# A selective-scan layer with routed experts: most of a softplus and one product moved from VectorE to GpSimd and ScalarE

## The chip, the cores and the metric

One core of a Trainium2 chip runs the whole program in one launch. The metric is the time of one execution in microseconds, lower is better. All data are float32.

## The reference, cut to what matters

The input is 2 sequences of 2048 rows of 128 numbers. A Mamba layer comes first, then a layer that sends each row to one of 8 small two-layer networks. The change touches the Mamba layer alone:

```python
xn = layer_norm(x, ln_g, ln_b);  xz = xn @ in_proj_w          # 128 -> 2 x 256
u, z = (xz[..., :Din], xz[..., Din:])                          # Din = 256
u = jax.nn.silu(depthwise_causal_conv(u, conv_w, conv_b))
dbc = u @ x_proj_w                                             # dt (8), B (16), C (16)
delta = jax.nn.softplus(dt @ dt_proj_w + dt_proj_b)
dA  = jnp.exp(delta[..., None] * A)                            # N = 16 states per channel
dBu = delta[..., None] * Bm[:, :, None, :] * u[..., None]
h = dA_t * h + dBu_t;  y = jnp.einsum('bdn,bn->bd', h, C_t)    # for each t in turn
out = ((y + u * D) * jax.nn.silu(z)) @ out_proj_w
```

softplus(v) is computed as relu(v) + log(1 + e) with e = exp(-|v|). Since 1 + e is rounded, a correction is added: with p = fl(1 + e), the logarithm used is log(p) + (e - (p - 1)).

## The kernel before, in words

The 4096 rows are cut into 8 chunks of 512 columns (time runs along the free axis). The function `mamba_layer` writes out one program for each engine, and its function `walk` runs `body(f, ...)` for the chunks f = 0 to 7: chunk 0 by itself, chunks 1 to 5 in a loop of the engine, chunks 6 and 7 by themselves. Beside the scans of chunk f each body prepares chunk f+1 (`second`), finishes chunk f-1 (`finish`), and normalises and projects chunk f+2 (`first`).

A chunk has 32 tiles k = 0 to 31 of 128 partitions x 512 columns: 8 groups (`gr`) of 4 tiles each. A group holds 32 channels, and a tile holds 4 of the 16 states of each. What happens to a tile:

- TensorE spreads w = delta*u of the group over the partitions (`spread_w`, L735, once a group).
- VectorE multiplies that by B (`mul`, L424) and scans along time (`scan`, L436). It works in pairs: two multiplies, two scans.
- ScalarE makes dA for the scan (`exp_tile`, L594) into a ring `da` of 8 tiles. So exp_tile(k) waits for scan k-8, and scan k waits for exp_tile(k).
- GpSimd saves the last column of a group's four tiles (`carry`, L339), then multiplies each tile by C in place in a ring `h` of 16 tiles (L348, "h*C" below). It begins a group when its four scans are done.
- TensorE sums the states of two groups (a "pair" of 8 tiles, `sum_states`, L746 and L753) when their h*C is done. Scan k with k divisible by 8 waits for the sum of the pair 16 tiles earlier, since it overwrites those tiles.

The softplus of chunk f+1 runs within body f. ScalarE makes |v| and relu(v) after tile 8 (`softplus_parts`), and after tile 18 e, 1+e and log(1+e) (`softplus_logs`, L563 to L571). Then, in the chunks 0 to 5, it loads the silu table and makes silu of u and z of chunk f+2 (L535, L542), where z waits for TensorE's `project_z` (L706), which stands in TensorE's order behind the sum of the first pair. The exponential table is loaded again (L529), and the tiles from 19 on follow. VectorE computes (p - 1) - log before tile 18 (`log1p_error`, L398). GpSimd, before group 4, computes e - that and adds relu (`softplus_sum`, L329, L331), which gives delta. VectorE computes w = delta*u before tile 26 (`delta_u`, L404), and the gate by silu(z) stands behind it (L412). SyncE replicates delta by 32 DMAs (`delta_replicate`, L258) once it is there. `delta`, `e`, `relu`, `ln` exist once; `w` twice, by the parity of the chunk.

The whole order within an engine is written out by hand; semaphores join the engines.

Of the kernel before, what the change touches and what calls it, by code (L numbers as in the profile page):

```python
# [13 lines left out]
def mamba_layer(nc, x, in_proj_w, conv_w, conv_b, x_proj_w, dt_proj_w, dt_proj_b, A_log, D, out_proj_w,  # L14
# [27 lines left out]
    with ExitStack() as ctx:  # L42
        def sb(name, shape):
            return ctx.enter_context(nc.sbuf_tensor(name, shape, F32))
# [26 lines left out]
        started = sb("started", [P, 1])  # L71
# [84 lines left out]
        d1_done = sem("d1_done")  # L156
        one_plus_ready = sem("one_plus_ready")
# [129 lines left out]
        def _(pool):  # L287
# [22 lines left out]
            g.memset(started[:, :], 0.0).then_inc(consts_ready, 1)  # L310
# [14 lines left out]
            def softplus_sum(n):  # L325

                flat = delta[:, :, :]
                pool.wait_ge(g_ready, n + 1)
                g.tensor_tensor(flat, e[:, :, :], flat, ALU.subtract).then_inc(d1_done, 1)  # L329
                pool.wait_ge(d1_done, n + 1)  # L330
                g.tensor_tensor(flat, flat, relu[:, :, :], ALU.add).then_inc(delta_ready, 1)  # L331

            def body(f, first, second, finish):
                for gr in range(G):
                    if gr == 4 and second:
                        softplus_sum(f + 1)
                    pool.wait_ge(scan_done, K * f + J * gr + J)
                    at0 = (J * gr) % H_RING
                    g.tensor_copy(carry[:, at(slot(f) + 1, 1), J * gr:J * gr + J].rearrange("p o k -> p (o k)"),  # L339
                                  h[:, at0:at0 + J, C - 1]).then_inc(carry_saved, J)  # L340
                    pool.wait_ge(consts_ready, 1)
                    pool.wait_ge(carry_saved, K * f + J * gr + J)
                    if gr == 0:
                        pool.wait_ge(bcrep_landed, 64 * f + 64)
                    for j in range(J):
                        hk = h[:, at0 + j, :]
                        c_rep = bc_rep[:, at(f % 2, 1), J + j, :].rearrange("p o t -> p (o t)")
                        g.tensor_tensor(hk, hk, c_rep, ALU.mult).then_inc(hc_done, 1)  # L348
# [3 lines left out]
        def _(dve):  # L352
# [41 lines left out]
            def log1p_error(n):  # L394

                dve.wait_ge(one_plus_ready, n + 1)
                dve.wait_ge(ln_ready, n + 1)
                v.scalar_tensor_tensor(out=delta[:, :, :], in0=delta[:, :, :], scalar=1.0, in1=ln[:, :, :],  # L398
                                       op0=ALU.subtract, op1=ALU.subtract).then_inc(g_ready, 1)

            def delta_u(n):
                dve.wait_ge(delta_ready, n + 1)
                dve.wait_ge(u_ready, 2 * n + 2)
                v.tensor_tensor(w[:, at(n % 2, 1), :, :].rearrange("p o h t -> p (o h) t"), delta[:, :, :],  # L404
                                u[:, at(n % UZ, 1), :, :].rearrange("p o h t -> p (o h) t"), ALU.mult).then_inc(w_ready, 1)
# [42 lines left out]
            log1p_error(0)  # L448
# [5 lines left out]
            delta_u(0)  # L454
# [8 lines left out]
            def body(f, first, second, finish):  # L463
                for k in range(0, K, 2):
                    if second and k == 18:
                        log1p_error(f + 1)
                    if finish and k == 10:
                        gate(f - 1, 1)
                    if second and k == 26:
                        delta_u(f + 1)  # L470
# [18 lines left out]
        def _(act):  # L489
# [71 lines left out]
            def softplus_logs(n):  # L561
# [9 lines left out]
                a.activation(ln[:, :, :], e[:, :, :], ACT.Ln, bias=1.0).then_inc(ln_ready, 1)  # L571
# [67 lines left out]
            def body(f, first, second, finish):  # L639
                for k in range(K):  # L640
# [9 lines left out]
                    if second and k == 18:  # L650
                        softplus_logs(f + 1)
# [4 lines left out]
                    if first and k == 18:  # L656
# [5 lines left out]
                    if second and k == 18:  # L662
                        to_exp()
# [774 lines left out]
```

## Time and profile before

| | us |
|---|---|
| runs of the kernel | 704.73, 705.13, 705.14 (median 705.13) |
| the profiled execution, its own time | 704.62 |
| its span, from the first to the last instruction | 702.9 |
| set-up and chunk 0's own preparation | 0 to 49.74 |
| 8 chunks | 49.74 to 539.5 |
| end of the Mamba layer | 539.5 to 554.9 |
| routing and experts | 554.9 to 702.9 |

| engine | busy us, share of the span |
|---|---|
| VectorE (DVE) | 599.1 (85%) |
| GpSimd (POOL) | 486.9 (69%) |
| TensorE (PE) | 483.1 (69%) |
| ScalarE (ACT) | 379.7 (54%) |

The share of an engine is a mean over stages with different limits. In the 8 chunks VectorE is busy without a gap; behind 554.9 no engine is.

### The profile page before, as it was taken

To read this page: it belongs to the slowest core of one execution; us is meant where nothing else is said; L and a number is where in the kernel's file an instruction comes from. 1 tells how busy PE (TensorE), PEld (TensorE's weight loads), DVE (VectorE), ACT (ScalarE), POOL (GpSimd) and SP (SyncE) were. 2 spreads that over 40 slices of the span, in tenths; PEclk is the share of its full clock that TensorE was granted. 3 is DMA by queue.
4 is the path that set the end of the run, shared out by engine and by line. 5 is a ranking of instruction groups with operands and counts; after the bars stand their busy time and mean duration, and the time that the engine had idled before them with its cause. 6 is when DMAs were issued, how large, how long until landed. Compare 5 with 4: busy or idle time off the path is not lost. (4 is left out here: it accounts for less than half of the span.)

```text
span 702.9 us, 9101 instructions
## 1 busy us (share of the span) xinstructions
PE 483.1 (69%) x1999; PEld 237.5 (34%) x1999; DVE 599.1 (85%) x990; ACT 379.7 (54%) x653; POOL 486.9 (69%) x460
## 2 busy tenths in 40 slices
PE   0888659756883976688396764858884713888774
PEld 0333113222331322233122311422451402878773
DVE  3379999999999999999999999999999393656553
ACT  1577846664684666468466636753553101655552
POOL 5505877696777769677776977777677353577774
PEclk9998769996996999699699877887798755999998
DMA  7074533313603431360344147133402198887760
GB/s 176 18 155 99 97 89 81 75 34 86 123 0 86 80 77 33 86 123 0 82 82 78 30 104 209 21 83 101 177 1 120 42 306 245 302 303 263 276 232 19
DMA packets 45964, 80.69 MB, mean 115 GB/s; under 512 B 9005, under 2 KB 18545, under 8 KB 45680
## 3 DMA queue, kind: packets, MB, share of 16 engines
q1 hardware_dynamic: 41408, 74.67, 39.8%
q0 software_dynamic: 2496, 4.76, 2.7%
q10 hardware_dynamic: 2032, 0.95, 0.7%
q8 instruction: 9, 0.15, 0.1%
q14 instruction: 19, 0.16, 0.1%
HBM read 31.46 MB, written 9.45 MB: 58 GB/s over the span
## 5 line engine op out<-in xcount | busy, mean ns | idle before, releaser
L348 POOL TENSOR_TENSOR h<-h,bc_rep 128x512 f32<-128x512 f32 x256 | 330.7, 1325 | 10.7 <-POOL carry L339 2.8
L436 DVE TENSOR_TENSOR_SCAN h<-da,carry,dbu 128x512 f32<-128x512 f32 x256 | 312.7, 1263 | 0.6 <-PE y_ps L753 0.6
L594 ACT ACTIVATE da<-delta_rep,a_rep 128x512 f32<-128x512 f32 x256 | 175.2, 717 | 132.9 <-DVE h L436 132.2
L424 DVE TENSOR_TENSOR dbu<-w_ps,bc_rep 128x512 f32<-128x512 f32 x256 | 163.1, 683 | 0.0
L735 PE MATMUL w_ps<-w,spread 128*128 (+1 forms) x128 | 85.6, 756 | 103.6 <-DVE dbu L424 102.9
L753 PE MATMUL y_ps<-h,gather 128*32 128x512 f32 x512 | 125.9, 637 | 8.0 <-POOL h L348 8.0
L339 POOL COPY carry<-h 128x4 f32 (+1 forms) x64 | 12.0, 188 | 127.3 <-DVE h L436 127.3
L735 PEld LDWEIGHTS w_ps<-w,spread 128*128 128x128 f32 x128 | 23.6, 218 | 142.3 <-issue 88.3
L753 PEld LDWEIGHTS y_ps<-h,gather 128*32 128x32 f32 x512 | 28.6, 118 | 110.8 <-issue 95.7
L698 PE MATMUL pa<-xn_t,w_tap 128*128 (+1 forms) x128 | 59.5, 611 | 1.6 <-ACT xn_t L522 1.0
L1089 POOL DMA_INDIRECT rows<-x_rows,id_in x39 | 38.0, 975 | 22.0 <-DMA x_rows<-x_ext 10.4
L1100 POOL DMA_INDIRECT out<-done_rows,id_out x39 | 39.5, 1012 | 19.6 <-issue 15.8
L1227 DVE TENSOR_SCALAR xhat<-rows 128x128 f32<-128x128 f32 x39 | 13.7, 351 | 40.5 <-DMA rows<-x_rows,id_in 40.5
L1366 PE MATMUL f_bank<-xhat_t,now 128*128 128x128 f32 x312 | 44.4, 287 | 1.3 <-ACT xhat_t L1283 1.3
L1283 ACT ACTIVATE xhat_t<-f_bank,now 128x128 f32<-128x128 f32 x39 | 17.9, 458 | 49.1 <-PE f_bank L1355 48.4
L1377 PE MATMUL f_bank<-now,hidden_t 128*128 128x128 f32 x312 | 41.9, 278 | 0.0
L1366 PEld LDWEIGHTS f_bank<-xhat_t,now 128*128 128x128 f32 x312 | 39.5, 198 | 2.0 <-issue 1.9
L1377 PEld LDWEIGHTS f_bank<-now,hidden_t 128*128 128x128 f32 x312 | 38.3, 193 | 0.1
L698 PEld LDWEIGHTS pa<-xn_t,w_tap 128*128 128x128 f32 x128 | 24.2, 194 | 34.7 <-issue 33.4
L1299 ACT ACTIVATE hidden_t<-f_bank,now 128x128 f32<-128x128 f32 x78 | 24.4, 364 | 20.2 <-PE f_bank L1366 20.2
L1355 PE MATMUL f_bank<-f_ident,xhat 128*128 128x128 f32 x39 | 12.4, 319 | 25.4 <-DVE xhat L1227 25.2
L1236 DVE TENSOR_SCALAR hidden_t<-f_bank,now 128x128 f32<-128x128 f32 x78 | 23.6, 344 | 6.6 <-PE f_bank L1366 6.1
(184 smaller groups left out, 617.3 us busy)
## 6 DMA issues: line engine op xcount, KB each, us to landing
now<-record SPq DMA_DIRECT2D x39, 579.0 KB, 3.8
bc_rep<-bc_scratch SPq DMA_DIRECT2D x32, 512.0 KB, 10.2
delta_rep<-delta SPq DMA_DIRECT2D x256, 64.0 KB, 2.0
record<-w_turned SPq DMA_DIRECT2D x2, 2048.0 KB, 11.2
x_rows<-x_ext SPq DMA_DIRECT2D x4, 532.0 KB, 9.0
x_ext<-in_L_attn_x SPq DMA_DIRECT2D x4, 512.0 KB, 9.6
xn_t<-in_L_ffn_W SPq DMA_DIRECT2D x1, 2048.0 KB, 10.2
w_turned<-xn_t SPq DMA_DIRECT2D x1, 2048.0 KB, 13.8
```

The costliest lines, as they stand in the source:

```text
L348: g.tensor_tensor(hk, hk, c_rep, ALU.mult).then_inc(hc_done, 1)
L424: v.tensor_tensor(dbu[k % 2][:, :], w_ps[gr % 2][:, :], bc_rep[:, at(f % 2, 1), j, :].rearrange("p o t -> p (o t)"), ALU.mult).then_inc(mu ...
L436: v.tensor_tensor_scan(h[:, k % H_RING, :], da[:, k % DA_RING, :], dbu[k % 2][:, :], carry[:, at(slot(f), 1), k], ALU.mult, ALU.add).then_ ...
L594: a.activation(da[:, k % DA_RING, :], delta_rep[:, gr, :], ACT.Exp, scale=a_rep[:, gr, j:j + 1]).then_inc(exp_done, 1)
L698: last = t.matmul(pa[half][:, :], w_tap[:, k, P * half:P * half + P], xn_t[:, xn_cols(n, k)], start=(k == 0), stop=(k == TAPS - 1))
L735: t.matmul(w_ps[gr % 2][:, :], spread[:, q, :], w[:, at(f % 2, 1), half, :].rearrange("p o t -> p (o t)"), start=True, stop=True).then_inc ...
L753: last = t.matmul(y_ps[half][DG * q:DG * q + DG, :], gather[:, :], h[:, k % H_RING, :], start=False, stop=(j == J - 1))
L1089: g.indirect_dma_start(out=rows[:, u, :], out_offset=None, in_=x_rows, in_offset=IndexOn(id_in[:, i:i + 1], 0)).then_inc(rows_in[u], 16)
L1100: g.indirect_dma_start(out=out, out_offset=IndexOn(id_out[:, i:i + 1], 0), in_=done_rows[:, i % RING, :], in_offset=None, bounds_check=T - ...
L1299: last = a.activation(hidden_t[:, u % 2, P * c:P * c + P], bk[2 + u % 2][:, P * c:P * c + P], ACT.Relu, bias=now[:, u, B1_AT + c:B1_AT + c ...
L1366: last = t.matmul(bk[2 + 2 * half + u % 2][:, P * c:P * c + P], now[:, u, W1_AT + f0:W1_AT + f0 + P], xhat_t[:, u % 2, :], start=True, sto ...
L1377: last = t.matmul(bk[6 + u % 2][:, 0:D], hidden_t[:, u % 2, P * c:P * c + P], now[:, u, W2_AT + D * c:W2_AT + D * c + D], start=(c == 0), ...
```

## The change

For chunks 1 to 7:

- GpSimd takes four steps for the next chunk, one each ahead of the groups 2, 3, 4 and 5: e - (p - 1), + log, + relu, and w = delta*u. Before it had two steps, both ahead of group 4.
- ScalarE computes p - 1 by one more activation with a bias column of -1 (`neg_one`), behind the logarithm. The whole block of e, log and silu now stands after tile 16, not 18.
- VectorE has neither `log1p_error` nor `delta_u` any more (chunk 0's own stay).
- GpSimd's h*C of a group is one instruction over 2048 columns, not four over 512.

```diff
-            def softplus_sum(n):
-                flat = delta[:, :, :]
-                pool.wait_ge(g_ready, n + 1)
-                g.tensor_tensor(flat, e[:, :, :], flat, ALU.subtract).then_inc(d1_done, 1)
-                pool.wait_ge(d1_done, n + 1)
-                g.tensor_tensor(flat, flat, relu[:, :, :], ALU.add).then_inc(delta_ready, 1)
+            def softplus_step(n, step):
+                d = delta[:, :, :]
+                if step == 0:
+                    pool.wait_ge(dm1_ready, n)
+                    g.tensor_tensor(d, e[:, :, :], d, ALU.subtract).then_inc(err_done, 1)
+                elif step == 1:
+                    pool.wait_ge(ln_ready, n)
+                    pool.wait_ge(err_done, n)
+                    g.tensor_tensor(d, d, ln[:, :, :], ALU.add).then_inc(log_done, 1)
+                elif step == 2:
+                    pool.wait_ge(log_done, n)
+                    g.tensor_tensor(d, d, relu[:, :, :], ALU.add).then_inc(delta_ready, 1)
+                else:
+                    pool.wait_ge(delta_ready, n + 1)
+                    pool.wait_ge(wrep_ready, G * n - G)
+                    g.tensor_tensor(w[:, at(n % 2, 1), :, :].rearrange("p o h t -> p (o h) t"), d,
+                                    u[:, at(n % UZ, 1), :, :].rearrange("p o h t -> p (o h) t"), ALU.mult).then_inc(w_ready, 1)
 
             def body(f, first, second, finish):
                 for gr in range(G):
-                    if gr == 4 and second:
-                        softplus_sum(f + 1)
+                    if 2 <= gr < 6 and second:
+                        softplus_step(f + 1, gr - 2)
...
-                    for j in range(J):
-                        hk = h[:, at0 + j, :]
-                        c_rep = bc_rep[:, at(f % 2, 1), J + j, :].rearrange("p o t -> p (o t)")
-                        g.tensor_tensor(hk, hk, c_rep, ALU.mult).then_inc(hc_done, 1)
+                    hk = h[:, at0:at0 + J, :]
+                    c_rep = bc_rep[:, at(f % 2, 1), J:2 * J, :].rearrange("p o j t -> p (o j) t")
+                    g.tensor_tensor(hk, hk, c_rep, ALU.mult).then_inc(hc_done, J)
...
# VectorE
-                    if second and k == 18:
-                        log1p_error(f + 1)
...
-                    if second and k == 26:
-                        delta_u(f + 1)
...
# ScalarE
                 a.preload_act_table_set("natural_log")
-                a.activation(ln[:, :, :], e[:, :, :], ACT.Ln, bias=1.0).then_inc(ln_ready, 1)
+                if isinstance(n, int) and n == 0:
+                    a.activation(ln[:, :, :], e[:, :, :], ACT.Ln, bias=1.0).then_inc(first_ln, 1)
+                else:
+                    a.activation(ln[:, :, :], e[:, :, :], ACT.Ln, bias=1.0).then_inc(ln_ready, 1)
+                    act.wait_ge(one_plus_ready, n + 1)
+                    a.activation(delta[:, :, :], delta[:, :, :], ACT.Identity, bias=neg_one[:, :]).then_inc(dm1_ready, 1)
...
-                    if second and k == 18:
+                    if second and k == 16:
                         softplus_logs(f + 1)
...
-                    if first and k == 18:
+                    if first and k == 16:
                         to_silu()
                         silu_u(f + 2, 0)
```

How the instructions now stand, first on ScalarE in chunk 0, from the tiles after `softplus_parts` to the chunk's end (da is written by exp_tile). Before:

```order
L558 ACTIVATE relu<-pa,dt_bias 128x512
L594 ACTIVATE da<-delta_rep,a_rep 128x512 x10
L563 ACTIVATE e<-ln 128x1024
L569 ACTIVATE delta<-e 128x1024
L570 ACT_TABLE_LOAD
L571 ACTIVATE ln<-e 128x1024
L526 ACT_TABLE_LOAD
L535 ACTIVATE u<-pa,conv_b_col 128x512 x2
L542 ACTIVATE zg<-pa 128x512 x2
L529 ACT_TABLE_LOAD
L594 ACTIVATE da<-delta_rep,a_rep 128x512 x13
```

The same place with the change:

```order
L567 ACTIVATE relu<-pa,dt_bias 128x512
L608 ACTIVATE da<-delta_rep,a_rep 128x512 x8
L572 ACTIVATE e<-ln 128x1024
L578 ACTIVATE delta<-e 128x1024
L579 ACT_TABLE_LOAD
L583 ACTIVATE ln<-e 128x1024
L585 ACTIVATE delta<-delta,neg_one 128x1024
L535 ACT_TABLE_LOAD
L544 ACTIVATE u<-pa,conv_b_col 128x512 x2
L551 ACTIVATE zg<-pa 128x512 x2
L538 ACT_TABLE_LOAD
L608 ACTIVATE da<-delta_rep,a_rep 128x512 x15
```

Two exponential tiles now stand behind the block, and L585 is new in it. Tile 17 is the first behind the block, where tile 19 was; no table load was added.

GpSimd in chunk 6, from group 3 to group 5. Before:

```order
L339 COPY carry<-h 128x4
L348 TENSOR_TENSOR h<-h,bc_rep 128x512 x4
L329 TENSOR_TENSOR delta<-e,delta 128x1024
L331 TENSOR_TENSOR delta<-delta,relu 128x1024
L339 COPY carry<-h 128x4
L348 TENSOR_TENSOR h<-h,bc_rep 128x512 x4
L339 COPY carry<-h 128x4
L348 TENSOR_TENSOR h<-h,bc_rep 128x512 x4
```

With the change, from the step ahead of group 2 to the copy of group 5:

```order
L334 TENSOR_TENSOR delta<-e,delta 128x1024
L354 COPY carry<-h 128x4
L362 TENSOR_TENSOR h<-h,bc_rep 128x2048
L338 TENSOR_TENSOR delta<-delta,ln 128x1024
L354 COPY carry<-h 128x4
L362 TENSOR_TENSOR h<-h,bc_rep 128x2048
L341 TENSOR_TENSOR delta<-delta,relu 128x1024
L354 COPY carry<-h 128x4
L362 TENSOR_TENSOR h<-h,bc_rep 128x2048
L345 TENSOR_TENSOR w<-delta,u 128x1024
L354 COPY carry<-h 128x4
```

The first step on delta now stands ahead of the h*C of the groups 2 and 3 too, and those are queued behind whatever it waits for.

## Rows read from the trace of the kernel before

**Rows 1.** Busy time by stretch: chunk 3, chunk 7, the experts; columns in first row.
```profile
core 0: us, PE busy (x) PEld busy (x) DVE busy (x) ACT busy (x) POOL busy (x), PEclk, DMA share, GB/s
234.25:295.93 61.68, 44.62 (x141) 15.90 (x140) 61.68 (x69) 38.30 (x57) 47.67 (x42) 0.86 0.34 69
480.93:539.50 58.57, 46.75 (x206) 23.42 (x206) 57.99 (x68) 29.25 (x57) 41.16 (x40) 0.83 0.24 81
554.90:702.90 148.00, 93.43 (x724) 86.38 (x724) 80.95 (x280) 58.64 (x162) 93.17 (x95) 0.84 0.71 236
```
**Rows 2.** Timeline of VectorE in chunk 3: start, length, instructions, count.
```profile
264.38 2.45 DVE L436 TENSOR_TENSOR_SCAN h<-da,carry,dbu 128x512 f32<-128x512 f32 x2
266.74 1.86 DVE L398 SCALAR_TENSOR_TENSOR delta<-delta,ln 128x1024 f32<-128x1024 f32 x1
268.52 1.28 DVE L424 TENSOR_TENSOR dbu<-w_ps,bc_rep 128x512 f32<-128x512 f32 x2
...
280.33 2.44 DVE L436 TENSOR_TENSOR_SCAN h<-da,carry,dbu 128x512 f32<-128x512 f32 x2
282.69 2.10 DVE L404 TENSOR_TENSOR w<-delta,u 128x1024 f32 x1
284.71 0.68 DVE L412 TENSOR_TENSOR yg<-y_ps,zg 128x512 f32<-128x512 f32 x1
```
**Rows 3.** Single lines over the whole run: ns shortest/median/longest, first and last start.
```profile
L398 DVE SCALAR_TENSOR_TENSOR delta<-delta,ln x8: 1225/1848/1865, 39.3 to 451.7; 128x1024 f32<-128x1024 f32 x8
L404 DVE TENSOR_TENSOR w<-delta,u x8: 1224/2094/2112, 43.1 to 467.7; 128x1024 f32 x5, 128x1024 f32<-128x1024 f32 x3
L348 POOL TENSOR_TENSOR h<-h,bc_rep x256: 1258/1270/2261, 57.5 to 543.6; 128x512 f32<-128x512 f32 x128
```
**Rows 4.** Timeline of GpSimd in chunk 3: groups 1 and 3, the two softplus steps.
```profile
249.03 4.95 POOL L348 TENSOR_TENSOR h<-h,bc_rep 128x512 f32<-128x512 f32 x4
...
263.79 5.94 POOL L348 TENSOR_TENSOR h<-h,bc_rep 128x512 f32<-128x512 f32 x4
269.69 2.36 POOL L329 TENSOR_TENSOR delta<-e,delta 128x1024 f32<-128x1024 f32 x1
272.12 2.38 POOL L331 TENSOR_TENSOR delta<-delta,relu 128x1024 f32<-128x1024 f32 x1
```
**Rows 5.** Timeline of ScalarE in chunk 3: tiles 16, 18 and 19 on, the block between.
```profile
250.94 0.72 ACT L594 ACTIVATE da<-delta_rep,a_rep 128x512 f32<-128x512 f32 x1 [1.65 <-DVE h L436]
...
255.07 0.72 ACT L594 ACTIVATE da<-delta_rep,a_rep 128x512 f32<-128x512 f32 x1 [2.24 <-DVE h L436]
...
257.16 1.06 ACT L569 ACTIVATE delta<-e 128x1024 f32<-128x1024 f32 x1 [0.42 <-ACT e L563]
...
260.60 1.28 ACT L526 ACT_TABLE_LOAD   x1
261.90 1.27 ACT L535 ACTIVATE u<-pa,conv_b_col 128x512 f32 x2
...
266.65 5.09 ACT L594 ACTIVATE da<-delta_rep,a_rep 128x512 f32<-128x512 f32 x8
```
**Rows 6.** Timeline of TensorE in chunk 3: sum of pair 0, project_z, sum of pair 2.
```profile
257.54 3.64 PE L753 MATMUL y_ps<-h,gather 128*32 128x512 f32 x16
262.64 1.98 PE L706 MATMUL pa<-xn_t,win 128*128 x4 [1.45 <-ACT u L535]
...
290.49 4.23 PE L753 MATMUL y_ps<-h,gather 128*32 128x512 f32 x16
```
**Rows 7.** Timeline of TensorE in chunk 0: the same two kinds of work, slower.
```profile
77.25 3.39 PE L706 MATMUL pa<-xn_t,win 128*128 128x512 f32 x4 [2.68 <-ACT u L535]
...
86.81 5.37 PE L753 MATMUL y_ps<-h,gather 128*32 128x512 f32 x16
```
**Rows 8.** Timeline of the Mamba layer's end: GpSimd's last group, TensorE behind it.
```profile
539.97 4.93 POOL L348 TENSOR_TENSOR h<-h,bc_rep 128x512 f32<-128x512 f32 x4
...
544.96 4.99 PE L753 MATMUL y_ps<-h,gather 128*32 128x512 f32 x16 [8.00 <-POOL h L348]
```

More of the change, by code:

```diff
@@ L70, in mamba_layer @@
         c_mean = sb("c_mean", [W1.shape[0], 1])
-        started = sb("started", [P, 1])
+        neg_one = sb("neg_one", [P, 1])
         stats = sb("stats", [P, BLOCKS, 6])
@@ L156, in mamba_layer @@
         d1_done = sem("d1_done")
+        dm1_ready = sem("dm1_ready")
+        err_done = sem("err_done")
+        log_done = sem("log_done")
+        first_ln = sem("first_ln")
         one_plus_ready = sem("one_plus_ready")
@@ L309, in _ @@
                 pool.wait_ge(gather_step, st + 1)
-            g.memset(started[:, :], 0.0).then_inc(consts_ready, 1)
+            g.memset(neg_one[:, :], -1.0).then_inc(consts_ready, 1)
             def inverse_roots(part, lo, hi):
@@ L392, in _, with log1p_error, delta_u @@
             variances(1, EARLY, BLOCKS)
-            def log1p_error(n):
-                dve.wait_ge(one_plus_ready, n + 1)
-                dve.wait_ge(ln_ready, n + 1)
+            def log1p_error():
+                dve.wait_ge(one_plus_ready, 1)
+                dve.wait_ge(first_ln, 1)
                 v.scalar_tensor_tensor(out=delta[:, :, :], in0=delta[:, :, :], scalar=1.0, in1=ln[:, :, :],
                                        op0=ALU.subtract, op1=ALU.subtract).then_inc(g_ready, 1)
[L401 to L405, printed above, removed]
+            def delta_u():
+                dve.wait_ge(delta_ready, 1)
+                dve.wait_ge(u_ready, 2)
+                v.tensor_tensor(w[:, 0, :, :], delta[:, :, :], u[:, 0, :, :], ALU.mult).then_inc(w_ready, 1)
             def gate(f, half):
@@ L447, in _ @@
             v.tensor_scalar(small_in[:, 0, :], small_in[:, 0, :], c_mean[:, 0:1], None, ALU.subtract).then_inc(centred, 1)
-            log1p_error(0)
+            log1p_error()
             dve.wait_ge(g_ready, 1)
@@ L453, in _ @@
             v.tensor_tensor(delta[:, :, :], delta[:, :, :], relu[:, :, :], ALU.add).then_inc(delta_ready, 1)
-            delta_u(0)
+            delta_u()
             dve.wait_ge(arep_mm, 1)
@@ L661, in body @@
                         silu_z(f + 2, 1)
-                    if second and k == 18:
+                    if second and k == 16:
                         to_exp()
```

## The prediction, made before the change was run

> **What bounds the kernel now.** I read the busy time by stretches first. Chunk 3 lasts 61.68 us and VectorE is busy for all 61.68; GpSimd is busy for 47.67, TensorE for 44.62, ScalarE for 38.30 [rows 1]. Chunk 7, which prepares no next chunk, takes 58.57 with VectorE at 57.99 [rows 1]. Behind 554.9 come 148 us that the change doesn't touch [rows 1]. Then I read the timelines of the engines in chunk 3. VectorE's rows follow each other with no idle time in brackets [rows 2], so in the chunks a microsecond off VectorE is one off the time, as long as the others still deliver. The others need their own timelines, since they must now deliver earlier.
>
> **What VectorE loses.** log1p_error starts at 266.74 and the next multiply at 268.52: 1.78 us. delta_u starts at 282.69 and the gate behind it at 284.71: 2.02 us [rows 2]. In chunk 0's preparation, with GpSimd idle, the same two lines took 1.225 and 1.224; the medians beside GpSimd's work are 1.848 and 2.094 [rows 3]. So it is the dear price that goes. Seven chunks (1 to 7) lose both: 7 x 3.80 = 26.6 us.
>
> **What GpSimd gains.** Two two-input operations over 1024 columns at 2.36 and 2.38 become four [rows 4]: 4.7 us more a chunk. It loses the stretching beside VectorE's operations: group 3 took 5.94, group 1 4.95 [rows 4], two such groups a chunk, 2.0 us. h*C over 2048 columns is not in the trace. One tile takes 1.270 [rows 3], 1024 columns 2.36; the 512 extra columns cost 1.09, so 2048 columns cost 2.36 + 2 x 1.09 = 4.54. Bounds: 4 x 1.09 = 4.36 with no fixed part, 4 x 1.27 = 5.08 with nothing saved. I take 4.54. (The Trainium skill, GPSIMD Engine Reference, section Performance versus the Vector engine, gives 4497 ns for a float32 add over 2048 columns, by which it would be 4.50; no run here shows it yet.) GpSimd's chunk is then 8 x (4.54 + 0.33 for the carry copy and its wait) + 4 x 2.4 = 48.6 us. VectorE's new chunk is 61.68 - 3.80 = 57.9. GpSimd keeps 9 us of slack, so only its order can hurt.
>
> **GpSimd's order.** Step 0 waits for ScalarE's p - 1. In chunk 3, tile 16 starts at 250.94 and tile 18 at 255.07; the block follows it, and the logarithm's end, where p - 1 is put in, is 260.60 - 255.07 = 5.53 behind [rows 5]. So p - 1 starts at 250.94 + 5.53 = 256.47. Its cost is that of 1 + e, 1.06 [rows 5]; a column as bias isn't in that row, and two exponentials with a column as scale, 2 x 0.72 [rows 5], are the upper bound, 1.44. It ends at 257.5. GpSimd is free of group 1 at 249.03 + 4.54 = 253.6 and waits 4 us, with group 2's h*C queued behind. From there it works without a gap: step 0 to 260.0, group 2 to 264.9, step 1 to 267.3, group 3 to 272.15, step 2 to 274.5, group 4 to 279.4, step 3 to 281.8, group 5 to 286.7, group 6 to 291.6; group 7 waits for its scans again. Who waits for that:
> - The sum of pair 1 (groups 2, 3), then scan 24. The sum takes 3.64 [rows 6], in chunk 0's slow case 5.37 [rows 7]: done at 275.8 or 277.5. Scan 24 started at 280.33 [rows 2] and now comes 1.78 earlier, at 278.55. Cover: 2.7 or 1.0 us.
> - The sum of pair 2 (groups 4, 5), 4.23 [rows 6]: done at 290.9. The next chunk's first scan comes a little over 1 us behind 295.93, less 3.80: 293.3. Cover 2.4 us.
> - delta is ready at 274.5, as before (272.12 + 2.38 [rows 4]), so the replicating DMAs start as before. w is ready at 281.8, over 10 us ahead of the next chunk's first multiply.
> So the four steps cost nothing, with one to three us of cover.
>
> **ScalarE's order.** Before, tile 19 followed the block, started 11.58 behind tile 18 (266.65 - 255.07 [rows 5]). Now tile 17 follows it. By ScalarE alone it would start at 250.94 + 11.58 + 1.07 = 263.6. But project_z stands behind the sum of pair 0, which ends at 257.54 + 3.64 = 261.2 [rows 6]; before, project_z started only at 262.64, having waited 1.45 for silu of u [rows 6]. Tile 19 came 4.01 behind that start. Now silu of u is there 3.1 earlier (4.13 of two tiles, less 1.07), so the sum decides: project_z at 261.2, tile 17 at 265.2, done at 265.9. Scan 17 is the second of the two scans that start at 264.38 [rows 2], so it is due at 265.6. VectorE idles 0.3 us there. Before, this place had some 4 us of cover. I take 0.3 in each of chunks 1 to 5, 1.5 us in all; in chunk 0 the sum comes earlier against its scans, and chunk 6 has no silu in its block. Bounds: 0, and with the slow TensorE of [rows 7] in every one, 5.37 - 3.64 + 3.39 - 1.98 = 3.1 more each, 5 x 3.4 = 17 us.
>
> **The end.** GpSimd's last group (4.93) stands ahead of the last sum [rows 8]: one instruction saves 0.4 us.
>
> **Sum**, against the profiled execution's own 704.62 (span 702.9): 704.62 - 26.6 + 1.5 - 0.4 = 679.1. That execution lay 0.5 below the median 705.13, so I forecast 679.6 us, 25.5 us or 3.6% faster. No other edit is on a path: the memset changes its value only, chunk 0's own softplus is the same.
>
> **Rivals.**
> 1. ScalarE's block starves the scans. For it: no cover left at tile 17, and TensorE's clock: the granted clock is 0.86 over chunk 3 [rows 1], so it stands at the lower of its two levels (1.2 and 2.4 GHz) for part of it, and the same matmuls took 3.39 in one chunk and 1.98 in another, 5.37 and 3.64 [rows 6, 7]. Against it: TensorE now idles less ahead of project_z. With 1 to 3.4 us in six bodies: 684 to 698, 688 say.
> 2. GpSimd is late beyond its cover. If 2048 columns take 5.3 us, and p - 1 the 1.44, group 3 ends 1.9 later, its sum at 277.7 or 279.4, and group 5 ends 3.4 later, its sum at 294.3: VectorE waits about 1 us twice a chunk. 7 x 1.5 = 10 us: 690. Against it: two lengths of the same operation in the trace lie on one line with a fixed part.
> 3. Slower: GpSimd becomes the bound. The place is h*C; it decides when 8 x (x + 0.33) + 9.6 exceeds 61.68, that is from x = 6.2 us a group. The trace has one price beyond that: 4 x 2.261, the longest single tile [rows 3], 9.04. A chunk would then take 84.6, seven of them 160 us more, 865 us and more. Against it: only tiles beside VectorE's two removed lines were that long, and the multiply and scan that stay have not stretched group 1 (4.95 for four [rows 4]).
> The Trainium skill (GPSIMD Engine Reference, section Engine selection) says that two-input elementwise work belongs on VectorE, since GpSimd is about twice as slow, and so speaks against this change. The trace agrees on the price, 2.36 against 1.22. By that rule, with the two added operations in full on the path, the sum would be 679.1 + 7 x 4.74 = 712.3. That needs a GpSimd without slack; with 47.67 of 61.68 busy I give it no more than the chance of rival 3.
> 4. VectorE's gain is smaller, as its remaining work stretches when GpSimd is busy longer. For it: contention was real for the removed lines. Against: scans are 2.44 or 2.45 a pair with and without GpSimd beside them. At 1% of a chunk, 0.6 x 7: 684.
>
> **Chances.** The forecast (677.5 to 683) 72%; rival 1, 11%; rival 2, 7%; rival 4, 6%; rival 3, with the rule beside it, 3%; something that takes the whole gain and no more, 1%. The range for 8 in 10: 677.5 to 687. Below 677.5 would need more than no stall at all (677.6 in the profiled execution's terms, 678.1 in the median's). A measurement of this kernel can tell about 0.2% from no change: faster by more 96%, within 1%, slower 3%.
>
> **What would show it.** VectorE: about 57.9 us a chunk, no L404 and L398 rows after 49.7. GpSimd: 2048 columns at 4.5; an idle time of about 4 us ahead of step 0, ended by ScalarE's p - 1; no gap to group 6. ScalarE: one L585 of 1.06 a chunk. VectorE's only new idle time a few tenths ahead of scan 17, ended by the exponential. The forecast is wrong if VectorE waits for TensorE's sums at scan 24 or at a chunk's first scan, if h*C takes over 5.1, or if tile 17's wait exceeds 1 us.

## The result, and the profile after

| | before | after |
|---|---|---|
| median of 4 runs each | 704.93 us (704.58 to 705.14) | 676.99 us (676.35 to 678.72) |
| ratio, 95% interval | | 0.9596 (0.9582 to 0.9610) |
| profiled execution: own time, span | 704.62, 702.9 | 677.56, 675.8 |

The change makes the kernel 4.0% faster, some 28 us. Forecast were 679.6 us with a range from 677.5: the direction and the mechanism in the chunks held, the gain was larger than the forecast by 2.6 us, and the time fell 0.5 us below the range.

Where the 27.1 us between the two profiled executions lie, with the experts counted from VectorE's first instruction there (555.0 before, 530.75 after):

| stretch | before | after | difference | forecast |
|---|---|---|---|---|
| set-up, to the first multiply of chunk 0 | 49.74 | 50.16 | +0.4 | 0 |
| chunks 0 to 6 | 431.18 | 406.72 | -24.5 | -26.6 + 1.5 |
| chunk 7 | 58.58 | 57.91 | -0.7 | 0 |
| end of the Mamba layer | 15.49 | 15.97 | +0.5 | -0.4 |
| experts | 147.86 | 145.03 | -2.8 | 0 |

The busy time by stretches for the kernel after: chunk 3, chunk 7, the experts (the same stretches as [rows 1]).
```profile
core 0: us, PE busy (x) PEld busy (x) DVE busy (x) ACT busy (x) POOL busy (x), PEclk, DMA share, GB/s
224.14:282.52 58.38, 46.37 (x142) 16.26 (x141) 58.05 (x68) 38.93 (x58) 46.75 (x20) 0.88 0.34 73
456.87:514.78 57.91, 44.51 (x207) 21.44 (x206) 57.91 (x68) 29.41 (x57) 37.75 (x16) 0.88 0.29 98
530.75:675.80 145.05, 93.71 (x724) 86.87 (x724) 81.27 (x280) 58.65 (x162) 93.39 (x95) 0.84 0.71 241
```
Chunk 3 lost 3.3 of its 61.68 us, and VectorE now idles 0.33 in it. GpSimd, with two operations more, is busy for less than before (46.75 against 47.67): its h*C no longer includes the long tiles beside VectorE's two lines, nor the starts of single tiles. The last row is the surprise: no line of it was changed, its busy times are those of before to 0.4 us, and it is 3 us shorter.

VectorE's timeline in chunk 3, from scan 15 on (start, length, engine, line, operation).
```profile
254.26 1.27 DVE L449 TENSOR_TENSOR_SCAN h<-da,carry,dbu 128x512 f32<-128x512 f32 x1
255.87 1.28 DVE L449 TENSOR_TENSOR_SCAN h<-da,carry,dbu 128x512 f32<-128x512 f32 x1 [0.33 <-ACT da L608]
257.06 1.27 DVE L437 TENSOR_TENSOR dbu<-w_ps,bc_rep 128x512 f32<-128x512 f32 x2
...
268.86 2.45 DVE L449 TENSOR_TENSOR_SCAN h<-da,carry,dbu 128x512 f32<-128x512 f32 x2
271.22 0.67 DVE L425 TENSOR_TENSOR yg<-y_ps,zg 128x512 f32<-128x512 f32 x1
```
Where [rows 2] had L398 and L404, the multiplies and the gate now follow the scans at once; the one idle time is scan 17's, for ScalarE's exponential, at the place and of the size that were forecast.

GpSimd's timeline in the same chunk, from group 1 to group 6 (the copies of single columns left out).
```profile
238.94 4.52 POOL L362 TENSOR_TENSOR h<-h,bc_rep 128x2048 f32<-128x2048 f32 x1 [0.17 <-POOL carry L354]
247.45 2.37 POOL L334 TENSOR_TENSOR delta<-e,delta 128x1024 f32<-128x1024 f32 x1 [3.99 <-ACT delta L585]
...
257.27 4.53 POOL L362 TENSOR_TENSOR h<-h,bc_rep 128x2048 f32<-128x2048 f32 x1 [0.17 <-POOL carry L354]
261.77 2.36 POOL L341 TENSOR_TENSOR delta<-delta,relu 128x1024 f32<-128x1024 f32 x1
...
268.91 2.35 POOL L345 TENSOR_TENSOR w<-delta,u 128x1024 f32 x1
...
276.38 4.53 POOL L362 TENSOR_TENSOR h<-h,bc_rep 128x2048 f32<-128x2048 f32 x1 [0.17 <-POOL carry L354]
```
Over all 64 groups h*C took:
```profile
L362 POOL TENSOR_TENSOR h<-h,bc_rep x64: 4507/4528/4549, 58.1 to 515.3; 128x2048 f32<-128x2048 f32 x64
```
4.53 us against the 4.54 taken, and 4.5 to 5.9 for four tiles before [rows 4]. The wait for p - 1 is 3.99 us, and from there GpSimd works without a gap, as forecast: step 3 was to end 47.6 us into the chunk (281.8 less 234.25), and ends at 271.26, 47.1 into it.

ScalarE in the block, as in [rows 5], and TensorE beside it, as in [rows 6].
```profile
240.82 0.72 ACT L608 ACTIVATE da<-delta_rep,a_rep 128x512 f32<-128x512 f32 x1 [1.65 <-DVE h L449]
...
246.24 1.13 ACT L585 ACTIVATE delta<-delta,neg_one 128x1024 f32<-128x1024 f32 x1
...
252.24 0.60 ACT L551 ACTIVATE zg<-pa 128x512 f32 x1 [2.29 <-PE pa L720]
...
255.00 6.85 ACT L608 ACTIVATE da<-delta_rep,a_rep 128x512 f32<-128x512 f32 x11
```
```profile
247.01 4.06 PE L767 MATMUL y_ps<-h,gather 128*32 128x512 f32 x16
251.00 1.98 PE L720 MATMUL pa<-xn_t,win 128*128 x4
...
261.86 5.16 PE L767 MATMUL y_ps<-h,gather 128*32 128x512 f32 x16 [2.34 <-POOL h L362]
```
p - 1 ends at 247.37, 23.2 us into the chunk, where 257.5 less 234.25 had been forecast, 23.25. The activation that adds -1 took 1.13, a little over the 1.06 assumed. project_z follows the sum of pair 0 at once, silu of z waits 2.29 for it, and tile 17 comes right behind. The sum of pair 1 was slow (5.16) and ended at 267.02, still 1.8 ahead of scan 24.

The end of the Mamba layer, as in [rows 8]: GpSimd's last group, TensorE behind it.
```profile
515.27 4.51 POOL L362 TENSOR_TENSOR h<-h,bc_rep 128x2048 f32<-128x2048 f32 x1 [0.17 <-POOL carry L354]
```
```profile
519.83 5.87 PE L767 MATMUL y_ps<-h,gather 128*32 128x512 f32 x16 [8.80 <-POOL h L362]
```
The group saved its 0.4 us (4.93 to 4.51), and the sum behind it gave back 0.9 (4.99 to 5.87) for the same matmuls, at a granted clock of 0.61 instead of 0.72, TensorE having idled 8.8 instead of 8.0 us.

In the experts GpSimd alternates gathers of rows (`rows<-x_rows`) and scatters (`out<-done_rows`), and their pace of some 2.6 us a tile carries a late start to the end. Its first scatter in the kernel before, and VectorE's instruction that makes the first rows for it:
```profile
595.26 0.94 POOL L1089 DMA_INDIRECT rows<-x_rows,id_in  x1 [0.30 <-issue]
603.49 1.03 POOL L1100 DMA_INDIRECT out<-done_rows,id_out  x1 [7.28 <-issue]
```
```profile
599.97 0.35 DVE L1248 SCALAR_TENSOR_TENSOR done_rows<-y,rows,base 128x128 f32<-128x128 f32 x1
```
And in the kernel after:
```profile
569.81 0.94 POOL L1103 DMA_INDIRECT rows<-x_rows,id_in  x1 [0.30 <-issue]
576.13 1.03 POOL L1114 DMA_INDIRECT out<-done_rows,id_out  x1 [5.38 <-DVE done_rows L1262]
```
```profile
574.87 0.35 DVE L1262 SCALAR_TENSOR_TENSOR done_rows<-y,rows,base 128x128 f32<-128x128 f32 x1
```
Before, the scatter started 3.17 us behind the end of its rows (600.32), and its idle time of 7.28 is put down to "issue", that is to nothing that the profile shows. (4.1 of the 7.28 pass before the rows are there, and would pass anyway.) After, it starts 0.90 behind them (575.23), released by VectorE. That is 2.27 of the 2.83 us; this late start is called the hold below. The other 0.56 is a balance: the first gather stands 1.2 us earlier in the stretch (its wait for x_rows is 9.7 instead of 10.4), and what follows takes 0.6 more.

### The profile page after: what moved, and what is told of

Same layout as the page of the kernel before. It is cut to its first block and busy times, and to the rows that moved or that the text cites. A ratio compares the mean times of both kernels' runs of the same rounds, so it can differ in the third digit from the quotient of the medians.

```text
span 675.8 us, 8904 instructions
## 1 busy us (share of the span) xinstructions
PE 486.8 (72%) x1999; PEld 234.6 (35%) x1999; DVE 573.2 (85%) x976; ACT 384.9 (57%) x660; POOL 477.3 (71%) x282
## 5 line engine op out<-in xcount | busy, mean ns | idle before, releaser
L362 POOL TENSOR_TENSOR h<-h,bc_rep 128x2048 f32<-128x2048 f32 x64 | 289.9, 4529 | 12.6 <-POOL carry L354 12.6
L608 ACT ACTIVATE da<-delta_rep,a_rep 128x512 f32<-128x512 f32 x256 | 173.1, 716 | 98.2 <-DVE h L449 97.5
L767 PE MATMUL y_ps<-h,gather 128*32 128x512 f32 x512 | 137.8, 688 | 25.5 <-POOL h L362 25.5
L749 PE MATMUL w_ps<-w,spread 128*128 (+1 forms) x128 | 82.2, 728 | 71.4 <-DVE dbu L437 70.5
L767 PEld LDWEIGHTS y_ps<-h,gather 128*32 128x32 f32 x512 | 30.4, 125 | 138.7 <-issue 94.2
L334 POOL TENSOR_TENSOR delta<-e,delta 128x1024 f32<-128x1024 f32 x7 | 16.5, 2361 | 27.3 <-ACT delta L585 27.3
```

The lines of the kernel that those rows point to most:

```text
L362: g.tensor_tensor(hk, hk, c_rep, ALU.mult).then_inc(hc_done, J)
L608: a.activation(da[:, k % DA_RING, :], delta_rep[:, gr, :], ACT.Exp, scale=a_rep[:, gr, j:j + 1]).then_inc(exp_done, 1)
L749: t.matmul(w_ps[gr % 2][:, :], spread[:, q, :], w[:, at(f % 2, 1), half, :].rearrange("p o t -> p (o t)"), start=True, stop=True).then_inc ...
L767: last = t.matmul(y_ps[half][DG * q:DG * q + DG, :], gather[:, :], h[:, k % H_RING, :], start=False, stop=(j == J - 1))
```

## The experiments

Each ratio is to the kernel before, run beside it on the same chip. Its medians there were 707.03 us beside the runs of `before_hc_one`, `after_hc_four`, `after_block_17` and `after_w_vector`, 705.97 beside `before_hc_short`, the two with 40 idle instructions and `after_again`, 705.40 beside `after_pad_89`, `after_third` and the two repetitions, and 705.33 beside the last three.

**The two parts of the change, each alone.** `before_hc_one` is the kernel before with h*C of four tiles in one instruction:
```diff
-                    for j in range(J):
-                        hk = h[:, at0 + j, :]
-                        c_rep = bc_rep[:, at(f % 2, 1), J + j, :].rearrange("p o t -> p (o t)")
-                        g.tensor_tensor(hk, hk, c_rep, ALU.mult).then_inc(hc_done, 1)
+                    hk = h[:, at0:at0 + J, :]
+                    c_rep = bc_rep[:, at(f % 2, 1), J:2 * J, :].rearrange("p o j t -> p (o j) t")
+                    g.tensor_tensor(hk, hk, c_rep, ALU.mult).then_inc(hc_done, J)
```


> The kernel before with h*C of a group as one instruction over 2048 columns, nothing else. GpSimd has slack in every chunk, so the chunks keep their 61.7 us. Theory A (the experts' time follows where GpSimd's code lies, since its first scatter was held up by a code load in the trace of before: done_rows ended at 600.3 and the scatter began at 603.5, with code loads between): this kernel has nearly the GpSimd program length of the changed one, so the first scatter follows its done_rows within 1 us, and the time is 0.4 us (end of the Mamba layer) + 2 to 3 us below before: 702.0. Theory B (the experts' time follows the rest: the DMA of x_rows and the TensorE clock at that moment): 704.5, the scatter still about 3 us behind its done_rows.

Measured: 716.51 us, ratio 1.0130 (1.0114 to 1.0146), slower than 707.03 by 9.5 us. Both times fell, and with them the premise that the chunks keep their 61.7 us; the first scatter did follow its rows within 1 us (0.90), as theory A had it. VectorE's two lines over the run, shortest/median/longest:
```profile
L397 DVE SCALAR_TENSOR_TENSOR delta<-delta,ln x8: 1224/2682/2699, 39.5 to 460.2; 128x1024 f32<-128x1024 f32 x8
...
L403 DVE TENSOR_TENSOR w<-delta,u x8: 1224/2655/2664, 43.3 to 477.0; 128x1024 f32 x5, 128x1024 f32<-128x1024 f32 x3
```
They took 1.848 and 2.094 before [rows 3], and the chunks 0 to 6 take 440.82 us instead of 431.18. GpSimd and VectorE at one such place:
```profile
158.76 4.51 POOL L347 TENSOR_TENSOR h<-h,bc_rep 128x2048 f32<-128x2048 f32 x1 [0.18 <-POOL carry L339]
```
```profile
161.68 2.66 DVE L403 TENSOR_TENSOR w<-delta,u 128x1024 f32 x1
```
GpSimd's instruction ends at 163.27 and VectorE's at 164.34, about 1.08 behind it. So it is at all 14 such meetings of this kernel and at all 14 of the kernel before (there GpSimd's tiles end at 82.47 and 98.64, for example, and VectorE's two lines at 83.55 and 99.72), whether 0.7 or 1.6 us of GpSimd's instruction were left. So VectorE's work is not slowed beside GpSimd's: it is held until the running instruction of GpSimd ends, and then takes its time. The price is about what is left of that instruction, which could be at most 1.27 us with single tiles and 4.5 with four in one. GpSimd's next instruction then pays in its turn (the 2.261 of [rows 3]). (The Trainium skill, SBUF — State Buffer, section "SBUF: two separate sides", has this as a rule: the port pair that the two engines share is locked for a whole instruction, by a VectorE operation with two SBUF inputs too, and the other blocks. These ends agree.)

`after_hc_four` undoes that part in the changed kernel (the loop over j above comes back):

> The changed kernel with h*C as four instructions again. GpSimd's group costs 4.95 instead of 4.54, so group 3 ends 0.8 later and group 5 1.6 later; the sums keep 0.5 to 1 us of cover. Theory A (code position): the experts' first scatter is late again, time 677.0 + 0.4 + 2 to 3 = 680. Theory B: 677.4. If the cover is gone, VectorE shows waits for TensorE's sums at scan 24 or at a chunk's first scan, and up to 1 us a chunk comes on top.

Measured: 680.02 us, 0.9635 (0.9611 to 0.9658). That is theory A's number, but not its cause: the first scatter starts 0.90 us behind its rows. Once more beside another run of the changed kernel (`after_third`, below):

> The changed kernel with h*C as four instructions, on one chip with the changed kernel. Mine: the chunks take the same (462.9 against 463.2 to 464.6 in the profiles so far), the end of the Mamba layer 0.4 more: 0.4 us above the changed kernel. Rival: GpSimd's later sums cost VectorE waits, 2 to 3 us above.

Measured: 679.80 us, 0.9631 (0.9612 to 0.9650). Against the changed kernel's 675.84 to 677.00 that is 3 to 4 us slower by the medians, 2.5 by the ratios beside each other (0.9631 and 0.9595). The profiled execution of the repetition shows VectorE's waits:
```profile
DVE h L450 <- PE y_ps L768: 2.6, 3, 1.5
DVE h L450 <- ACT da L609: 0.4, 1, 0.4
```
Three waits for TensorE's sums, 2.6 us in all, which the changed kernel shows in none of its three executions but for one of 0.6. With four single tiles (4.95 a group) GpSimd is 0.4 us later with every group, and its covers of 1 to 3 us are used up at times: two of the waits are 1.46 at the first scan of chunk 1 and 0.82 at its scan 24, the latter behind a sum that took 6.60 us. The size is not fully accounted for: the profiled execution of `after_hc_four` had none of these waits. It was the fastest of its six, and 2.2 us of its 3 above `after_third` lie in the experts (147.15), which vary so without any hold (below).

**w = delta\*u back on VectorE.** `after_w_vector` takes step 3 from GpSimd and puts it before tile 26 on VectorE again (`delta_u` as it was before):
```diff
-                    if 2 <= gr < 6 and second:
+                    if 2 <= gr < 5 and second:
                         softplus_step(f + 1, gr - 2)
...
+                    if second and k == 26:
+                        delta_u(f + 1)
```


> The changed kernel with w = delta*u of chunks 1 to 7 on VectorE again, ahead of tile 26 as before. Theory of the prediction: VectorE pays 2.02 us a chunk, 7 x 2.02 = 14.1, and GpSimd's group beside it takes 1 us more: 677.0 + 14.1 = 691.1. Rival (only the uncontended price counts, 1.22 a chunk, the rest being given back by GpSimd): 685.6.

Measured: 705.16 us, 0.9978 (0.9967 to 0.9990). One operation of 1.22 us returns, and of the whole gain 0.2% is left.
```profile
L413 DVE TENSOR_TENSOR w<-delta,u x8: 1226/3986/4310, 42.8 to 466.8; 128x1024 f32 x5, 128x1024 f32<-128x1024 f32 x3
```
The median is 3.99, since it waits for the rest of an h*C of four tiles. At 158.21 it starts 2.0 into one that runs from 156.19 to 160.70, and ends at 161.78; all seven end 1.08 behind GpSimd's instruction. Together they take 27.7 us, and the chunks of this kernel take 490.17, 27.7 more than those of the changed kernel without a wait (462.47, `after_third`). Both forecasts, 691.1 and 685.6, had priced the operation by what it cost beside single tiles or by itself.

**The contention taken away, the operations kept.** `before_hc_short` makes h*C of groups 3 and 5 over one column instead of 512 (it leaves out C in the other 511), so that GpSimd is idle beside VectorE's two lines:
```diff
-                        hk = h[:, at0 + j, :]
-                        c_rep = bc_rep[:, at(f % 2, 1), J + j, :].rearrange("p o t -> p (o t)")
+                        cols = 1 if gr in (3, 5) else C
+                        hk = h[:, at0 + j, 0:cols]
+                        c_rep = bc_rep[:, at(f % 2, 1), J + j, 0:cols].rearrange("p o t -> p (o t)")
```


> The kernel before with the h*C of the groups 3 and 5 over 1 column instead of 512 (511 of 512 columns of those tiles are left without C). GpSimd is then nearly idle beside VectorE's log1p_error and delta_u. If the two are stretched by GpSimd's work on the shared side of the memory: they take 1.22 each, as in chunk 0's preparation, and each of 7 chunks loses 0.6 + 0.85 us: 704.9 - 10.3 = 694.6. Rival (they are longer for another reason, as the order of VectorE's own instructions or ScalarE's and TensorE's accesses beside them): 1.85 and 2.09 stay, 704.9.

Measured: 695.74 us, 0.9850 (0.9831 to 0.9869), 10.2 us faster.
```profile
L399 DVE SCALAR_TENSOR_TENSOR delta<-delta,ln x8: 1187/1192/1226, 40.8 to 443.9; 128x1024 f32<-128x1024 f32 x8
...
L405 DVE TENSOR_TENSOR w<-delta,u x8: 1187/1192/1225, 44.6 to 459.2; 128x1024 f32 x5, 128x1024 f32<-128x1024 f32 x3
```
Of the 3.80 us a chunk that the change takes off VectorE, 1.56 was this waiting, (1.848 - 1.192) + (2.094 - 1.192), 10.9 in seven chunks; the chunks 0 to 6 are 10.8 shorter here (420.36).

**ScalarE's block one tile later.** `after_block_17` moves the block behind tile 17 (`k == 16` becomes `k == 17` in the three conditions), so that tile 17 does not wait for it and tile 18 does.

> The changed kernel with ScalarE's block after tile 17 instead of 16. Tile 18 is then the first behind it, and is due one pair later than tile 17 was: VectorE's five waits of 0.3 to 0.4 us for the exponential (1.6 us in all) go. GpSimd's step 0 comes 1.2 us later, which leaves 0.6 us and more of cover ahead of scan 24. Mine: 675.4. Rival: the later steps make VectorE wait for the sum of pair 1 at the lower TensorE clock, 0.5 us a chunk: 677 or more.

> The changed kernel with ScalarE's block after tile 17, on one chip with the changed kernel. If the five waits of 0.3 us for the exponential are all there is to save: 0 to 1.6 us below the changed kernel. Rival: later sums of the states, 0 to 1 us above.

Measured: 679.69 us, 0.9614 (0.9600 to 0.9627), and 680.38, 0.9642 (0.9621 to 0.9662). It is not faster, rather 0.2 to 0.5% slower, though VectorE's wait for da is gone from its profile (one wait of 0.3 for a sum is left). Everything behind the block, p - 1 and with it GpSimd's chain of steps, comes a tile later. What exactly it costs was not found in the two traces, whose chunks are 463.8 and 463.5 us (`after_third`: 462.5) and which are the fastest of their five executions each. The 675.4 expected for it is missed.

**The changed kernel twice more**, to see what varies.

> The changed kernel unchanged, for another profile. Theory A: experts 145.0 us again, the first scatter within 1 us of its done_rows. Theory B: the experts' time differs between executions of the same program as much as between the two kernels, since the runs of the changed kernel spread over 676.35 to 678.72; then the first scatter or the gathers behind it stand elsewhere.

> The changed kernel unchanged, on the same chip as the three others of this call: the base for them. 677 to 679.

Measured: 677.00 us, 0.9586 (0.9574 to 0.9599), and 675.84, 0.9595 (0.9571 to 0.9619). In `after_again` theory A held: the experts take 145.13, and the scatter's gap is 0.90. `after_third` came out below the 677 to 679 expected; in its profiled execution no scan waits. TensorE there, and ScalarE:
```profile
245.32 3.63 PE L767 MATMUL y_ps<-h,gather 128*32 128x512 f32 x16
248.96 1.99 PE L720 MATMUL pa<-xn_t,win 128*128 x4
```
```profile
251.67 1.28 ACT L538 ACT_TABLE_LOAD   x1
252.97 3.17 ACT L608 ACTIVATE da<-delta_rep,a_rep 128x512 f32<-128x512 f32 x5
```
Its chunk 3 starts at 223.66. The sum starts 21.7 into the chunk, not 22.9, and takes 3.63, not 4.06. The granted clock tells the two apart. The stretch just ahead of the sum, first in the execution of the result (from 240.0), then in `after_third` (from 239.5), with the clock third from the end:
```profile
240.00:247.00 7.00, 4.77 (x8) 1.25 (x6) 7.00 (x9) 5.73 (x6) 3.46 (x1) 0.82 0.28 53
239.50:245.30 5.80, 3.57 (x8) 1.06 (x6) 5.80 (x7) 4.50 (x5) 3.51 (x1) 1.00 0.38 73
```
So TensorE is part of the time at the lower of its two levels there, and the two matmuls ahead of the sum (L760) take 1.91 us instead of 1.02; in the sum itself the clock is 0.89 against 1.00. `after_pad_40` (0.84 in that stretch) has the wait too, `after_again` (1.00) hasn't. So tile 17 starts 29.3 into the chunk and not 30.9, and scan 17 is not held. The chunks 0 to 6 take 404.58 us there: 26.6 less than before, what VectorE was to lose.

The same comparison gives the full price of the wait. The chunks 1 to 5 take 57.84 to 58.01 us without it and 58.29 to 58.36 with it, 0.43 more in the mean, though the idle time is 0.33; the chunks 0 and 6, which have no wait, agree to 0.01. The other 0.10 is that of two scans that no longer overlap: a pair takes 2.45 us together, 1.27 and 1.28 apart.

**The first scatter in the experts.** `before_pad_40` gives GpSimd in the kernel before 40 idle instructions, ahead of its first gather, where it waits for x_rows:
```diff
+            for pad in range(40):
+                g.memset(spare[:, pad:pad + 1], 0.0)
             pool.wait_ge(ids_ready, 1)
```


> The kernel before with 40 memsets of one column each on GpSimd in the experts, at the point where it waits some 10 us for the DMA of x_rows anyway. They cost nothing there, but move the code behind them by 40 instructions. Theory A (code load at the first scatter): the scatter follows its done_rows within 1 us, or the hold-up moves to another instruction; the time changes by 2 us or more, 702.5. Theory B: 704.9.

Measured: 702.19 us, 0.9951 (0.9938 to 0.9965). Forty instructions more make the kernel before 3.8 us faster by the medians, 3.5 by the ratio; the scatter's gap is 0.90, and the experts take 144.94, as in the changed kernel (145.03). Its chunks take 489.06, against 489.77, whose chunk 7 has a wait of 0.6. The same 40 in the changed kernel:

> The changed kernel with the same 40 memsets. Theory A: the position of the experts' code changes and with it the time, either way, by up to 3 us: 677 to 680. Theory B: 677.0.

Measured: 676.99 us, 0.9580 (0.9567 to 0.9594), no difference: there is nothing to win there. Then 89, which was meant to put the first scatter of the changed kernel at the same place in GpSimd's program as in the kernel before:

> The changed kernel with 89 one-column memsets on GpSimd where it waits for the DMA of x_rows. That puts the experts' first scatter at place 251 of GpSimd's program, where it stands in the kernel before and in the one with the shortened h*C, the only two whose scatter began 3.2 and 3.6 us behind its done_rows, right behind two code loads. Theory A (code load, set by the place in the program): the gap is 3 us or more again instead of 0.90, and the time 2.3 us above the changed kernel's in this call. Theory B (something else in the experts): gap 0.90, same time.

Measured: 678.29 us, 0.9623 (0.9607 to 0.9639). The hold did not come back (gap 0.90):
```profile
575.71 1.08 POOL L1117 DMA_INDIRECT out<-done_rows,id_out  x1 [5.85 <-DVE done_rows L1265]
```
But this is not the same place. The 251 leaves out the waits for semaphores, which are instructions of that program too. With them, and with the loop's body counted once, the traces have 324 GpSimd instructions ahead of the scatter in the kernel before and in `before_hc_short`, and 332 here. Eight places are more than the five that take the hold away in the next runs (329), so this run does not say whether the place alone decides. Last, other shifts of the kernel before.

> The kernel before with 5 one-column memsets on GpSimd where it waits for the rows of x ahead of the experts. Theory A (the first scatter is held up by the load of a piece of GpSimd's program, whose border lies just ahead of it): 5 instructions move the border less than the few instructions of the first gather and scatter are long, so the hold stays near: either the gap behind done_rows stays about 3 us, or the first gather is late instead; time within 0.2% of before, 704 to 707. Theory B (anything that shifts the program at all takes the hold away): gap 0.90, first row of outputs leaves 2.3 us earlier, 702, as with 40.

> The same with 16 memsets. Theory A: the border now falls ahead of the first gather, where GpSimd waits for the rows anyway: gap 0.90 and 702 us. Theory B: 702 us too. A load that is tied to time and not to the program's place would leave the gap at 3 us and the time at 705.

> The same with 80 memsets. If only the border's place matters, 702 us as with 40, the memsets (some 0.06 us each, 5 us) being hidden in the wait for the rows of x, which is over 8 us long; if pieces of the program are of 60 to 80 instructions, the hold comes back and the time is 704 to 705.

| kernel | median | ratio, 95% | gap of the first scatter | experts (profiled) |
|---|---|---|---|---|
| before (705.97 beside the 40) | 705.33 | | 3.17 | 147.86 |
| 5 instructions | 702.67 | 0.9963 (0.9951 to 0.9976) | 0.90 | 145.09 |
| 16 | 702.83 | 0.9971 (0.9959 to 0.9983) | 0.90 | 144.00 |
| 40 | 702.19 | 0.9951 (0.9938 to 0.9965) | 0.90 | 144.94 |
| 80 | 703.44 | 0.9973 (0.9962 to 0.9984) | 0.90 | 146.16 |

With 5:
```profile
594.77 0.94 POOL L1090 DMA_INDIRECT rows<-x_rows,id_in  x1 [0.30 <-issue]
601.39 1.03 POOL L1103 DMA_INDIRECT out<-done_rows,id_out  x1 [5.67 <-DVE done_rows L1251]
```
Each of the four shifts removes the hold, even that of five instructions, and none makes a gather late instead. They make the kernel 1.9 to 3.8 us faster. `before_hc_short`, with quite other times in the chunks and the code in its old place, keeps it (gap 3.59). So the hold follows where the code lies, and not GpSimd's work or the chunks ahead. The experts' time varies besides: without the hold it is 144.0 to 147.2 us in the 15 other profiled executions, so a single profile's total does not show the hold; the gap does. In the traces' record of DMA transfers, two on the queue for instructions (q14) begin at 601.46 and 601.84 in the kernel before, between the rows' end (600.32) and the scatter (603.49); `before_hc_short` has them at 593.02 and 593.30, ahead of its scatter at 595.15. In the 15 other traces none begins between the rows' end and the scatter (with 5: 602.23, behind the scatter at 601.39). That a load of code holds the scatter fits all of this, but the load itself was not switched by itself. (The Trainium skill, Runtime: NRT & Kernel Launch, section "Instruction fetch mechanics", says that an engine's instructions are loaded in blocks of 256 while it works, mostly hidden, and that a branch out of the loaded blocks waits for a load. No run here shows where the blocks' borders lie in GpSimd's program, so whether one lies at the scatter stays open.)

## Why the prediction was right, and where it was wrong

**What VectorE loses: right.** 26.6 us were worked out, and `after_third`, which has no wait, shows 431.18 - 404.58 = 26.60 (`after_again` 26.57). What the prediction called "the dear price" is now known to be a wait for GpSimd's running instruction: 1.56 of the 3.80 us a chunk, by `before_hc_short`.

**What GpSimd gains: right.** 4.53 for 4.54, and the slack kept. (By the Trainium skill, GPSIMD Engine Reference, section Performance versus the Vector engine, it would be 4.50; the trace agrees to 0.03.) What the prediction did not see is that this edit depends on the other. It priced h*C in one instruction by GpSimd's time alone, -0.4 us; without the edit on VectorE it costs 9 us in the chunks (498.71 against 489.77), and with both of VectorE's lines gone it is worth 2.5 to 4 us. The -0.4 was too small there, and why is known only in part.

**GpSimd's order: right.** The 4 us wait, its end, the work without a gap and the cover at scan 24 (1.8 us, forecast 1.0 to 2.7) are as written.

**ScalarE's order: right in place and size, but it varies.** Forecast 0.3 in each of five chunks, 1.5 in all. The profiled execution's waits of VectorE hold the row:
```profile
DVE h L449 <- ACT da L608: 1.6, 5, 0.4
```
`after_pad_40` has 1.5 in five as well, and `after_again` and `after_third` have none at this place, as the sum of pair 0 comes earlier at a higher clock. A wait costs 0.43, not 0.3, since it parts the pair of scans; five of them are the 2.1 us by which the profiled execution's chunks 0 to 6 exceed those of `after_third`. So nothing is left for rival 4.

**The end: half right.** The group saved 0.4; the last sum, at a lower clock, took 0.9 more.

**The failed step: "Behind 554.9 come 148 us that the change doesn't touch".** The text of the program is untouched there, but the time is not: 2.8 us went in the profiled executions, where the prediction had put nothing. 2.27 is the first scatter's hold. The trace of before showed it: 7.28 put down to "issue", 3.17 of it behind the end of the rows that the scatter sends. The prediction took that stretch as a constant, and so let its range end where no stall was left in the chunks, at 677.5. The runs with idle instructions show that the hold went with each shift of the code that was tried, and the change removes instructions from GpSimd's program ahead of it. What holds the scatter stays open. The kernel before without the hold (`before_pad_40`, 702.19) and the changed kernel beside it (`after_again`, 677.00) are 25.2 us apart, and the forecast was 25.5.

The profiled execution, 677.56, lies 1.5 below the 679.1 of the sum. The experts' -2.8 is offset in part by the rest: set-up +0.4, chunks 0 to 6 +0.6, the end +0.9, chunk 7 -0.7. That last one is a wait of 0.6 for a sum that comes and goes (it is in before, where VectorE was so not quite without a gap in the eight chunks, and in `after_again`; 0.3 in the two profiles with the block after tile 17, nothing in the others). The remaining 1.1 us of the 2.6 is how the profiled executions lie to their medians: 0.5 was added for that of before, and that of after lies 0.6 above its own. So the forecast's closeness owes something to items that nobody forecast.

**The rivals.** 1, 2 and 3 are excluded in the profile: no wait over 0.4 at tile 17, none for GpSimd, and GpSimd 46.75 busy in 58.38. That holds for the changed kernel as it is; with h*C in four instructions a milder form of rival 2 appears (2.6 us of waits in `after_hc_four_again`). Two operations of 2.36 more on an engine with slack cost nothing here, and w alone on VectorE cost 28 (`after_w_vector`). (The rule of the Trainium skill, GPSIMD Engine Reference, section Engine selection, has such work on VectorE. The prediction's estimate by it was 712.3; the runs say the opposite for this kernel.)

## What to carry to other kernels

Where two engines hold each other up, price an instruction of the one by what is left of the other's running instruction, and do not lengthen that other's instructions before the held ones are gone: h*C in one instruction was +1.3% alone and about -0.4% beside the rest. Edits that look independent can so be worth 0.2% together with one left out and 4% with all. And read the stretches that a change doesn't touch for idle time put down to "issue" that goes on after the data are there: here such a hold went with each of four small changes in the length of a program, so a range should leave room for it, 2 to 3 us in this kernel.

## What the runs showed of the hardware that was not expected

- A VectorE operation with two inputs in SBUF (128x1024, 1.19 to 1.23 us alone) that meets a running h*C of GpSimd ended 1.08 us behind that one's end at all 35 meetings in three kernels: it took 1.8 to 2.1 us beside 512-column tiles, 2.6 to 2.7 at two places and 3.6 to 4.3 at another beside 2048-column ones. The multiply and the scan, with one large input in PSUM (w_ps, dbu) and one in SBUF, are not held: medians of 0.68 and 1.26 us, at most 0.71 and 1.29, with GpSimd busy beside them.
- GpSimd's two-input float32 operations took 1.27, 2.36 and 4.53 us for 512, 1024 and 2048 columns.
- Five idle instructions in one engine's program made the whole kernel 2.7 us faster; one instruction, 24 us behind them, started 0.90 us behind its data instead of 3.17.
- With the program unchanged, the sum of pair 0 in chunk 3 started 22.9 or 21.7 us into the chunk and took 4.06 or 3.63 us in two executions, with granted clocks of 0.82 and 1.00 just ahead of it. That decides whether VectorE waits at scan 17, 2.1 us over five chunks.
